# Rotated key parts added on VectorE ahead of the key sums, with four reorders, in a fused attention and mixture-of-experts kernel

## The diff under test

VectorE adds `ks` onto `kc` behind a drain, and the key sums take `kc` alone. TensorE may write the key banks again once they are read (`kt_read`), and starts the key sums once the sums are there (`kr_ready`). The four reorders: the constants are loaded behind the second quarter of x; the convolution weights are spread behind the norm of both halves; the first half of conv2 waits for four of conv1's eight gelus; the last two chunks of the feed-forward share one root.

```diff
                 sp.dma_start(x_tm[:, q * n:(q + 1) * n, :], x_v[:, q * n:(q + 1) * n, :]).then_inc(x_in[q], 16)
-                if q == 0:
+                if q == 1:
                     sp.dma_start(cst[:, :], a["consts"]).then_inc(const_in, 16)
...
                 dve.drain()
-                if p == 0:
-                    conv_weights()
+            conv_weights()
...
                     dve.scalar_tensor_tensor(ks[:, od], bank[hf][:, 0::2], SHIFT, sin_tm[:, od], ALU.add,
-                                             ALU.mult).then_inc(kr_ready, 1)
+                                             ALU.mult).then_inc(kt_read, 1)
+                dve.drain()
+                for hf in range(2):
+                    s = slice(hf * HALF, (hf + 1) * HALF)
+                    dve.tensor_tensor(kc[:, s], kc[:, s], ks[:, s], ALU.add).then_inc(kr_ready, 1)
...
-            for j in range(XCHUNKS // 2, XCHUNKS):
+            for j in range(XCHUNKS // 2, XCHUNKS - 2):
                 add_routed(j)
                 ffn_stats(j, 0)
                 scale_of(CT, EPS_LN, rstd2)
                 ffn_norm(j, 0)
+            for j in range(XCHUNKS - 2, XCHUNKS):
+                add_routed(j)
+                ffn_stats(j, j % 2 * CT)
+            scale_of(2 * CT, EPS_LN, rstd2)
+            ffn_norm(XCHUNKS - 2, 0)
+            ffn_norm(XCHUNKS - 1, CT)
...
-                pe.wait_ge(c1_done, CG * (b + 1))
                 for hf in range(2):
+                    pe.wait_ge(c1_done, CG * b + (hf + 1) * CG // 2)
...
                         if n:
-                            pe.wait_ge(kr_ready, 2 * n - 1 + hf)
+                            pe.wait_ge(kt_read, 2 * n - 1 + hf)
...
                 for t in range(BT):
-                    for k, part in enumerate((kc, ks)):
-                        ins = pe.matmul(bank[3][:, 0:H + 2], part[:, t * P:(t + 1) * P], ht[r][:, t, :],
-                                        start=(t == 0 and k == 0), stop=(t == BT - 1 and k == 1))
+                    ins = pe.matmul(bank[3][:, 0:H + 2], kc[:, t * P:(t + 1) * P], ht[r][:, t, :], start=(t == 0), stop=(t == BT - 1))
```

More of the change, by code:

```diff
@@ L270, in block_kernel @@
         kr_ready = sem("kr_ready")
+        kt_read = sem("kt_read")
         kvden_ps = sem("kvden_ps")
```

## The program it belongs to

```python
xn = layernorm(x)
x + attn(xn) + moe(xn)

# attn
h = conv1d_grouped(xn.T, conv1_w, conv1_b); h = gelu(h); h = conv1d_grouped(h, conv2_w, conv2_b)
h = layernorm(h.T + xn)
for i in range(4):                      # linear_attention, 16 heads of 8
    q = gelu(h @ Wq + bq) + 0.21; k = gelu(h @ Wk + bk) + 0.21; v = h @ Wv + bv
    q_r, k_r = rope(q), rope(k)         # x * cos + pair_swapped(x) * sin
    z = 1 / (q . mean(k) + 1e-6)
    kv = einsum("bhnd,bhne->bhde", k_r, v) / n
    h = layernorm(einsum("bhnd,bhde->bhne", q_r, kv) * z + h)
f = gelu(h @ W1 + b1) @ W2 + b2
attn = layernorm(f + h)

# moe: 64 experts, the best 6 of 4 groups of 8; a shared gated unit beside them
```

## Baseline

| what | value |
|---|---|
| median of 3 runs | 715.39 us (714.61 to 715.62) |
| the profiled execution, its own time | 714.32 us |
| its span | 712.5 us |
| mean granted TensorE clock | 0.976 |
| TensorE matmul busy | 641.9 us, 90% |
| TensorE weight load busy | 514.0 us, 72% |
| VectorE busy | 512.9 us, 72% |
| ScalarE busy | 370.1 us, 52% |
| GpSimd busy | 458.7 us, 64% |
| chain that ended last | TensorE 76%, VectorE 12%, ScalarE 6% |
| key sums, L1410, 512 matmuls | 66.0 us busy, in the chain with 8% |
| GpSimd busy share, 320.6 to 338.4 us | 0.6 (0.7 in the slices ahead) |
| GpSimd busy share, 338.4 to 356.3 us | 0.2, and 0.7 behind it |

### Profiler output for the unedited kernel

How to read it: one execution, slowest core, us unless ns; L and a number is a source line. 1 busy time by engine, 2 the same in 40 slices (tenths; PEclk the granted TensorE clock), 3 DMA queues, 4 the chain that set the end, 5 groups by cost and what they waited for, 6 DMA issues and landing times.

```text
span 712.5 us, 15670 instructions
## 1 busy us (share of the span) xinstructions
PE 641.9 (90%) x4568; PEld 514.0 (72%) x4569; DVE 512.9 (72%) x1774; ACT 370.1 (52%) x766; POOL 458.7 (64%) x417
## 2 busy tenths in 40 slices
PE   0799888969999699999999999799999999989992
PEld 0753443347777599999999998577777777757772
DVE  5998579964787566666666766377878787875886
ACT  0654346435565465555555555265666655568430
POOL 1040578775777777776278888888877787777000
PEclk9999999989999899999999999899999999999997
DMA  8999999679112388887889997332221122122111
GB/s 284 224 129 381 175 297 398 238 272 372 46 50 57 104 267 264 265 270 217 269 268 243 254 248 193 46 38 35 35 49 49 49 42 51 47 53 38 31 45 45
DMA packets 64744, 114.68 MB, mean 161 GB/s; under 512 B 10674, under 2 KB 34612, under 8 KB 61748
## 3 DMA queue, kind: packets, MB, share of 16 engines
q1 hardware_dynamic: 41652, 88.76, 41.1%
q0 software_dynamic: 23040, 25.29, 16.5%
HBM read 55.02 MB, written 58.98 MB: 160 GB/s over the span
## 4 chain that ended last, share of the span: by engine, by line
PE 76%; DVE 12%; ACT 6%; issue 2%; DVEq 2%; DMA 1%; SPq 0%; ACTq 0%
PE bank L1569 10%; PE bank L1550 10%; PE bank L1410 8%; PE bank L1395 5%; PE bank L1542 5%; PE bank L1240 5%; PE bank L1464 5%; PE bank L1465 4%; PE bank L1302 3%; PE bank L1474 3%; PE bank L1558 2%; PE bank L1274 2%; PE bank L1486 2%; PE bank L1450 2%; ACT u L1103 2%
## 5 line engine op out<-in xcount | busy, mean ns | idle before, releaser
L501 POOL DMA_INDIRECT rows_in<-xn_r,addr x192 | 193.9, 1010 | 55.3 <-issue 54.5
L509 POOL DMA_INDIRECT xn_r<-rows_out,addr x128 | 181.5, 1418 | 55.1 <-issue 38.7
L1550 PE MATMUL bank<-arena,u 128*128 x640 | 84.7, 275 | 0.3 <-ACT u L1197 0.3
L1569 PE MATMUL bank<-arena,u 128*128 x640 | 84.6, 275 | 0.0
L509 POOL DMA_INDIRECT arena<-rows_out,addr x64 | 65.8, 1029 | 19.5 <-issue 19.5
L1550 PEld LDWEIGHTS bank<-arena,u 128*128 128x128 f32 x640 | 77.8, 192 | 0.6 <-issue 0.6
L1197 ACT ACTIVATE u<-bank 128x512 f32<-128x512 f32 x80 | 47.6, 597 | 58.8 <-PE bank L1542 58.1
L1569 PEld LDWEIGHTS bank<-arena,u 128*128 128x128 f32 x640 | 77.8, 192 | 0.3 <-issue 0.2
L909 DVE TENSOR_TENSOR u<-u,bank 128x256 f32<-128x256 f32 x80 | 33.7, 421 | 57.7 <-ACT u L1205 56.1
L1410 PE MATMUL bank<-u 128*128 128x130 f32 x512 | 66.0, 291 | 8.8 <-DVE u L831 8.8
L1410 PEld LDWEIGHTS bank<-u 128*128 128x128 f32 x512 | 64.4, 207 | 9.3 <-DVE u L831 9.3
(11 more groups left out here) (182 smaller groups left out, 1250.3 us busy)
## 6 DMA issues: line engine op xcount, KB each, us to landing
rows_in<-arena SPq DMA_DIRECT2D x20, 1032.0 KB, 24.3
u<-rows_in SPq DMA_DIRECT2D x80, 258.0 KB
rows_out<-u SPq DMA_DIRECT2D x80, 256.0 KB
arena<-in_wgu SPq DMA_DIRECT2D x1, 4096.0 KB
arena<-in_wed SPq DMA_DIRECT2D x1, 4096.0 KB
arena<-x_pairs SPq DMA_DIRECT2D x16, 255.5 KB, 14.0
rows_in<-xn_r,addr POOLq DMA_INDIRECT x192, 6.5
x_tm<-in_x SPq DMA_DIRECT2D x4, 512.0 KB, 6.1
```

Of the source, the lines that this page charges most:

```text
L501: pool.indirect_dma_start(xs[p][:, :], bass.IndirectOffsetOnAxis(addr[:, q:q + 1].bitcast(U32), 0), xn_w[:, t, :], None).then_inc(scattere ...
L509: pool.indirect_dma_start(dst, None, ys[p][:, :], bass.IndirectOffsetOnAxis(addr[:, q:q + 1].bitcast(U32), 0), compute_op=ALU.add if add e ...
L1550: ins = pe.matmul(bank[2 + b][:, t * P:(t + 1) * P], xT[b][:, t * P:(t + 1) * P], wgu_sb[:, bass.ds(expert(r, t), 1), :].rearrange("p a v ...
L1569: ins = pe.matmul(bank[6 + b][:, t * P:(t + 1) * P], hT[b][:, t * P:(t + 1) * P], wed_sb[:, bass.ds(expert(r, t), 1), :].rearrange("p a v ...
```

## On the chip

Slower: a run takes 0.92% more time than it did.

The kernel became slower. Eleven executions of the kernel after have a median of 722.64 us (716.72 to 726.74), eleven of the kernel before 715.39 us (712.97 to 719.44). The ratio is 1.0092 with a 95% interval of 1.007 to 1.0114, so 6.6 us are lost by the ratio and 7.3 by the medians. The profiled execution of after took 724.95 us, its span (first to last instruction) is 723.2 us; it is the third longest of the eleven, and its trace shows 10.7 us more than the trace of before (712.5 us).

The account below looks back on a forecast made before the run. TensorE, and VectorE almost as much, were taken to hold the attention stages. Of some 12 us gained, 9 ahead of the experts, 3 to 5 kept plus 3 from the second attention stage save 7: 708 us, 701 to 714 in 8 of 10.

Parts of the forecast that it names:

- the scatters start with the routing, which does not move, and end near 336 us: Experts: GpSimd's scatters keep their start and end near 336 us; the second half, due near 342, needs them.
- I take 3 to 5 of the 9 us as kept: Ahead of the experts: 9 of some 12 us gained lie there, and 3 to 5 of them survive.
- 3.6 us forecast ahead of the convolution: Norms and loads: the 2.6 us gap between the norms goes, and x's second quarter lands up to 1 us earlier.
- 3.2 forecast: Convolutions: conv2 starts without the 0.8 us gap behind conv1, four times.
- A saving of 3 us from the second attention stage: Attention behind the experts: 3 us saved, added to what is kept from ahead of the experts.
- Rounds without the root: Steady attention steps without the norm's root: about 0.9 us shorter than 16.27 us, with TensorE waiting some 0.9 us.
- rounds with it: Steady attention steps with the norm's root: VectorE sets them, 17.1 us, 0.8 longer; a pair comes out even.
- The first round: First key sum of each attention stage, 6.84 us at half speed: half saved, 3.4, less 1.4 for the sums.
- The last round: Last step of each attention stage: a gain of 0.5 to 0.9 us.
- The tail: End of the kernel: pairing gives about 0.2 us, since the last chunk still needs the last matmuls.
- The way to the other side that the prediction named: Attention: VectorE sets all steady steps, not only those with the root; 14 steps at +0.8 us make 720 us.

## Looking back

### Why the prediction was wrong

**Main cause.** The kernel after loses 6.6 us by the ratio because GpSimd's scatters, which hold back the second half of the experts, end later, while TensorE arrives there earlier. In the two profiled executions the last scatter went out at 340.29 us instead of 334.43, and TensorE stood still for 8.36 us in the middle of the experts, where before it had no wait. With one round of scatters left out, the kernel after took 713.9 us and the kernel before, cut in the same way, 713.36: with this gate away, 0.5 us of the loss is left (hardly more than 3 us by the intervals of the two). The sums on VectorE are not free either: they cost 3.6 us behind the experts in a kernel that had them alone, and that kernel's median lost 4.4 us.

**The step that failed: "the scatters start with the routing, which does not move, and end near 336 us".** The prediction named the gate, and took only 3 to 5 of the 9 us gained ahead of it as kept, but it took the gate's own time as fixed. It moved the wrong way. The conv weights were put behind the second norm, exactly where GpSimd starts to add a bias over 4096 elements. One VectorE instruction of 0.55 us then took 9.22 us and ended with GpSimd's. Where the conv weights stood before, between the norms, GpSimd had nothing to do; there the price of the bias addition was 3.21 us, paid by one small instruction of the routing (0.23 us by itself). The routing ended later for it, and the first scatter went out 2.0 us later (78.42 instead of 76.40 us). Putting the conv weights back between the norms, and nothing else, brought the kernel to 716.65 us, about 5 us better; the first scatter came 2.1 us earlier, the last 8.9. Cutting GpSimd's addition to one tile shortened the blocked instruction to 0.81 us. That shows GpSimd's instruction as the cause of the stall. The Trainium skill, page "SBUF — State Buffer", section "SBUF: two separate sides", says that VectorE and GpSimd share a pair of ports that one instruction holds to its end, and that a VectorE operation with two SBUF inputs needs it against a GpSimd operation that reads SBUF. The traces agree: the blocked instruction has two SBUF inputs and ended 0.4 us behind GpSimd's in both lengths.

**The rest of the later end is only partly explained.** From first to last scatter the profiled execution of after took 3.9 us more than before. One round waits for the transfers of the round before, and that wait was 7.1 us in after and 5.0 in before (two waits). In the other kernels it was 2.3 to 4.1 us, but 5.7 in after and 5.9 in before with one round of scatters left out later on. It comes while the experts' weights, 8 MB, are loaded (issued at 144.5 us after and 149.1 before), but the time of that issue does not decide it: three kernels that issued it between 143.3 and 144.7 us waited only 2.3 to 4.1 us. How much of it belongs to the change and how much to the single execution stays open.

**"I take 3 to 5 of the 9 us as kept": none were.** At the queries of the fifth attention step, the last ahead of the experts, 4.7 us had been gained, not 9. Of the 3.6 us forecast ahead of the convolution 1.15 came: its first matmul was at 40.14 us instead of 41.29, though the first norm ended 2.8 us earlier and the 2.6 us between the norms were gone. In after it waited for the blocked conv weights, but these were not the limit: with GpSimd's addition cut to one tile, and the weights ready some 8 us earlier, it came at 40.10 us, when the load of its input landed. The prediction had left this load out. From there to the first queries the gain was 1.6 us of 3.2 forecast, at a mean granted clock of 0.92 instead of 0.98 over this stretch, and 1.9 us in the four rounds behind. Of these 4.7 us nothing reached the end of after's trace, since TensorE had no more than a moment of slack at the gate: in the trace of before, the second half's rows were allowed to load at 336.76 us and TensorE needed them at 340.45, and such a load took 3 us. That leaves a slack of some 0.7 us in this execution. Over all executions before, the gate was not free even then: without it the kernel before gained 2.4 us. Where the scatters ended earlier, some of the gain was kept: with the conv weights back between the norms the sixth queries came at 446.38 us instead of 449.08.

**"A saving of 3 us from the second attention stage": a loss of 3 us.** The mechanism of the rounds (attention steps) was right and its sizes nearly so. Rounds without the root took 15.5 to 15.6 us (15.4 forecast), rounds with it 17.2 to 17.8 (17.1 forecast). There are five with and four without, so they come out at +2.7 us and not even. The first round gave 1.8 us; 2.0 were forecast. The last round was forecast 0.5 to 0.9 us shorter and became 2.6 us longer. In it VectorE brings the values later, since sums, quotient, residual and statistics stand ahead of them in its order. TensorE waits for them and restarts at a lower clock. The windows of the last round, from the last queries to the first matmul that multiplies them by the key-value sums, and from there until these matmuls are done, show both; the columns are the length, the busy times of TensorE, its weight loads, VectorE, ScalarE and GpSimd, the granted clock, the DMA share and GB/s. Before:

```profile
613.99:626.96 12.97, 11.76 (x99) 10.38 (x97) 12.13 (x32) 6.61 (x17) 9.92 (x11) 1.00 0.17 46
626.96:632.20 5.24, 4.28 (x37) 4.07 (x37) 2.05 (x4) 3.79 (x9) 4.02 (x5) 1.00 0.21 53
```

After:

```profile
622.58:636.51 13.93, 9.34 (x76) 7.94 (x76) 13.30 (x34) 6.13 (x16) 10.79 (x11) 1.00 0.19 48
...
636.51:643.37 6.86, 5.90 (x36) 5.69 (x37) 1.96 (x3) 3.79 (x9) 5.34 (x6) 0.75 0.23 60
```

The first stretch is 1.0 us longer; in it TensorE once waits 1.75 us for VectorE. The second is 1.6 us longer with the same matmuls, at a mean granted clock of 0.75 instead of 1.00.

**The tail: 0.2 us forecast.** With the reorders alone the stretch from the last queries to the end was 98.3 us instead of 98.5. The pairing of the last chunks is worth that 0.2: it saves a root, but VectorE then waits 2.94 us for the last matmuls.

**The way to the other side that the prediction named** was that VectorE sets all steady rounds. It did not: rounds without the root have VectorE waiting 1.9 us for ScalarE. That the measured 722.64 us lie near the 720 that were given for it is luck; the cause was another.

### What to carry to other kernels

Where two chains meet at a gate, here the matmul stages and the scatters, price both: time gained on one is worth no more than the slack at the gate, and a move that costs the other one is paid in full and again as a slow restart. Before an instruction of VectorE is moved, look at what GpSimd runs at the new place; here a multiplication with two SBUF inputs, and a short comparison with one, waited for the end of a long GpSimd addition. And before time is booked as gained, ask what else the next stage waits for, here the load of its input. Where work is moved from one engine to another that is nearly full, count the rounds in which the second is the limit, and follow the last round of the pipeline by itself, where nothing hides the longer order.

### What the runs showed of the hardware

- One GpSimd addition over 128 x 4096 elements (9.35 to 9.89 us) stopped a VectorE multiplication of 128 x 384 for 9.22 us, and in other kernels a VectorE comparison of 128 x 128 for 3.21 us instead of 0.23. Both started behind GpSimd's instruction and ended 0.1 to 0.4 us behind its end. The comparison has one SBUF input; other instructions of VectorE with one SBUF input, such as the maxima (1.19 us for 16 of them before and after), ran beside the same GpSimd instruction at their normal length in the trace of before.
- GpSimd seems to wait for VectorE in the same way. Its addition measured 9.89 us where a VectorE sum of 1.23 us had begun 0.06 us before it, and 9.35 us where one of 0.69 us had; the two pairs differ by the same 0.54 us.
- After the wait of 8.36 us TensorE's mean granted clock was 0.58 over the next 5.65 us, between its two levels of 1.2 and 2.4 GHz, and the next chunk took 2.6 us more. After a wait of only 1.75 us in the last round, behind a stretch in which TensorE was busy for 9.34 of 13.93 us, the clock fell too: pairs of matmuls went from 0.39 to 0.64 us for about 3 us, in the whole change and with the sums alone.
